# Cross-attention and six local-attention layers: centring on GpSimd, row products cut to 64x64, bias products and context means moved, one-column waits

## The chip, the cores and the metric

The kernel runs on one core of a Trainium2 chip. A core has TensorE (PE, with its weight loads shown apart as PEld), VectorE (DVE), ScalarE (ACT), GpSimd (POOL) and SyncE (SP), which issues DMAs. The metric is the device time of one execution in microseconds (us). TensorE has a clock of 2.4 GHz that can be granted at half, 1.2 GHz; the profile gives the granted share.

## The reference

```python
def xattn(q, k, v, ...):                     # q = layernorm(x), k = v = ctx; 64 x 64 x 128, 4 heads of 32
    ig = concat([q, k, v]) @ igate_kernel + igate_bias
    fg = concat([q, k, v]) @ fgate_kernel + fgate_bias
    cs = cumsum(log_sigmoid(fg), axis=2)
    log_D = where(tril, cs - cs^T, -inf) + ig^T
    max_log_D = max(log_D, axis=-1)
    C = (qh @ kh^T / sqrt(32)) * exp(log_D - max_log_D)
    n = maximum(abs(sum(C)), exp(-max_log_D))
    h = C / (n + 1e-6) @ vh                  # then normalised by head, times outnorm_scale

def ffn(x):                                  # q = layernorm(x1)
    for i in range(6):
        x = attn(shift_tokens(x), Wqkv[i]) + x       # 16 heads of 64, l2norm, rotary, windows of 32
        x = feed_forward(shift_tokens(x), ln, W1[i], b1[i], W2[i], b2[i]) + x
    return x

x = x + xattn(layernorm(x), ctx, ctx)
x = x + ffn(layernorm(x))
```

## The kernel before

All 64 sequences of 64 tokens stay in SBUF. The kernel has two parts, written by hand as one instruction stream for each engine with semaphores between them; the order in the code is the order of execution.

The first part works on 8 units of 512 tokens (8 sequences). **Stage A** normalises the tokens and makes the gates. For each unit u: DVE sums (x_sum, L1310), ACT takes the mean (L942), DVE centres (x_centre, L1322), ACT squares (L954), DVE sums the squares (x_variance, L1327), ACT makes the rate in two operations (L959, L961), POOL multiplies (x_norm, L381), PE transposes (norm_transposes, L558), ACT keeps the result (keep_norm, L972). PE also transposes the context (L545), which DVE keeps (keep_context, L1332), and makes gate products (L569, L570: 8 output rows of 512) that ACT keeps (L967) and PE transposes back (L577), and DVE adds the gates' bias (keep_gates, L1341). For the values, DVE sums the context by head (c_sum_of, L1316), ACT takes the mean (L948), POOL centres (centre_values, L375). Then a **scan** over all sequences on DVE and ACT, with transposes on PE (L709, L710). Then **mixing**: PE makes each unit's exponent of the decay matrix in PSUM (weight_rows: a causal product L605, a full 128x512 product with a row of the identity spread out, L608, and 32 products of 64x64, L613), scores (mixing_scores, L629) and values (mixed_values, L648). DVE, ACT and POOL normalise the result, add x and normalise again (POOL L389, L396, L404, L412), and PE transposes it (x1_transposes, L685; its copy is ACT L1062). POOL, ACT and DVE also prepare the first weights of the second part.

bias_products (L590) multiply a vector of each of the six layers with columns of that layer's first feed-forward weight, 12 MATMULs for a layer with one moving column; DVE adds the sums (add_biases, L1350 to L1354) and releases vec_ready. warm issues bf16 products whose output nobody reads.

The second part is 96 steps (16 a layer), each for one pair of 64x2 token groups, software-pipelined: step(k) does the projections of pair k (L673 to L675), the attention of k-1 and the feed-forward of k-2 to k-4, in loops over steps of a layer. On DVE the end of step(k) is rotary (L1480), squares' sums (L1467) and newton_ops (L1513 to L1532), nine operations that make rinv. POOL multiplies by rinv (L453) and PE transposes the product (L747). Two times a step PE issues carry_wait (L536), a tiny product with no reader that carries a semaphore wait, so that the 64 products of values (L795) behind it need none.

Of the kernel before, what the change touches and what calls it, by code (L numbers as in the profile page):

```python
# [68 lines left out]
def transformer_program(nc, x, ctx_in, wgate, bgate, outnorm, wqkv, qscale, kscale, wo, w1, w2, vec,  # L69
                        rot_c, band_c, causal_c, out):  # L70
    with ExitStack() as stack:
# [105 lines left out]
        shift_sums = SC[1][:, 448:448 + 6 * DEPTH]  # L177
# [10 lines left out]
        c_sum, c_mean, h_size, h_rate = stat16[0:2], stat16[2:4], stat16[4:6], stat16[6:8]  # L188
# [171 lines left out]
        def _(pool):  # L360
# [10 lines left out]

            def centre_values(u):

                pool.wait_ge(c_meaned, u + 1)
                gps.tensor_tensor(vst[:, 16 * u:16 * u + 16, 0:XD], g3(ctok[:, tiles(u)], XD), bc(c_mean[u % 2], XD),  # L375
                                  ALU.subtract).then_inc(c_centred, 1)
# [154 lines left out]
        def _(pe):  # L531
            mm = nc.tensor.matmul

            def carry_wait(col=0):

                mm(OT[0][:, col:col + 1], identb[:], identb[:, 0:1], start=True, stop=True)  # L536
# [11 lines left out]
            def warm(n):  # L548

                for k in range(n):  # L550
                    mm(OT[0], identb[:], identb[:].unsqueeze(1).broadcast_to([128, 4, 128]), start=True, stop=True)
# [42 lines left out]
            def weight_rows(u):  # L594
# [22 lines left out]
            def mixing_scores(u):  # L617
# [3 lines left out]
                if u == 0:  # L621
                    pe.wait_ge(gates_kept, 2 * UNITS)
# [29 lines left out]
            def project(p, a, u, first, L, *before, hoisted=False):  # L652
# [11 lines left out]
                if isinstance(p, int) and p == 0 and not hoisted:  # L664
# [4 lines left out]
                    if bk is SC[1]:  # L669
                        pe.wait_ge(vec_ready, 1)  # L670
# [20 lines left out]
            warm(10)  # L691
            for u in range(UNITS + 3):
                if unit(u):
                    context_transposes(u)
                if u == 0:
                    warm(6)
                if u == 1:
                    warm(4)
                if unit(u - 1):
                    norm_transposes(u - 1)  # L700
                if unit(u - 2):
                    gate_products(u - 2)
                if unit(u - 3):
                    gate_transposes(u - 3)

            bias_products(0, 2)
# [5 lines left out]
            bias_products(2, 3)  # L712
# [5 lines left out]
            for i in range(UNITS):  # L718
                weight_rows(i + 2)
                mixed_values(i)  # L720
# [12 lines left out]
            bias_products(3, DEPTH)  # L733
            x1_transposes(UNITS - 1)

            def transposes(p, a, u, *before):
# [4 lines left out]
                if ahead(p, a, u) and u == 0:  # L741
                    pe.wait_ge(x1_kept, UNITS)
                    pe.wait_ge(vec_ready, 1)
# [179 lines left out]
        def _(act):  # L923
# [20 lines left out]
            def c_mean_of(u):  # L944

                act.wait_ge(c_summed, u + 1)
                since(act, c_centred, u - 1)
                fn(c_mean[u % 2], c_sum[u % 2], ACT.Copy, scale=1.0 / XD).then_inc(c_meaned, 1)  # L948
# [25 lines left out]
            for u in range(UNITS + 2):  # L974
                if unit(u):
                    x_mean_of(u)
                    x_square(u)
                if unit(u - 1):
                    c_mean_of(u - 1)
                if unit(u):  # L980
                    x_rate(u)
                if unit(u - 1):
                    keep_norm(u - 1)
                if unit(u - 2):
                    keep_rows(u - 2)
# [305 lines left out]
        def _(dve):  # L1291
# [20 lines left out]
            def c_sum_of(u):  # L1312

                dve.wait_ge(ld_ctx[piece(u)], 16)
                since(dve, c_meaned, u - 1)
                v.tensor_reduce(c_sum[u % 2], g3(ctok[:, tiles(u)], XD), AX_X, ALU.add).then_inc(c_summed, 1)  # L1316

# [419 lines left out]
```

## Time and profile before

| | |
|---|---|
| median of 3 runs | 2904.12 us (2901.47 to 2907.11) |
| the profiled execution, its own time | 2906.13 us |
| its span | 2904.3 us, 106555 instructions |
| PE busy | 2803.0 us, 97% |
| PEld busy | 2284.4 us, 79% |
| DVE busy | 2644.7 us, 91% |
| ACT busy | 2307.3 us, 79% |
| POOL busy | 2361.8 us, 81% |
| mean granted clock | 0.988 |

The span is what the profiler saw of the program; the execution's own time has some 2 us around it. The stretches by the timeline: stage A to 51.9 us, scan to 56.8, mixing to 126.8, the tail of the first part to 150.3, the first steps to 178.4, and from there the loops, a step in about 28.2 us. PEclk is the granted clock as a share of full. A busy time is the sum over the instructions of a group; in brackets stands the idle time of the engine before them and what ended it. L12 is line 12 of the kernel. The PE rows hold several MATMULs (x4) and show the time from the first start to the last end; ends are modelled, so starts are the surer numbers.

### The profile page before, as it was taken

What the parts mean: (1) busy time and instruction counts of PE and PEld (TensorE: products, weight loads), DVE (VectorE), ACT (ScalarE), POOL (GpSimd) and SP (SyncE); (2) the same over time, 40 slices, a digit from 0 to 9 for tenths busy, and PEclk for the clock granted to TensorE, in tenths of its full rate; (3) what the DMA queues carried; (4) which work ended last, traced back from release to release, by engine and by line L of the source; (5) the groups of instructions that cost most, each with busy time, mean ns of one, the idle gap of its engine ahead of it and who ended that gap; (6) DMA issues with size and microseconds to landing.
All of it is one profiled execution on the core that took longest, in us unless ns stands there. A gap on an engine that the chain in (4) does not pass through costs nothing.

```text
span 2904.3 us, 106555 instructions
## 1 busy us (share of the span) xinstructions
PE 2803.0 (97%) x38735; PEld 2284.4 (79%) x38735; DVE 2644.7 (91%) x3955; ACT 2307.3 (79%) x4230; POOL 2361.8 (81%) x2207
## 2 busy tenths in 40 slices
PE   7889999999999999999999999999999999999998
PEld 3668888788888878888878888878888877888886
DVE  5589999999999999999999999989999999999995
ACT  3467888878888878888788888878888888888885
POOL 2678888888888888888888888888888888888883
PEclk8799999999999999999999999999999999999999
DMA  4000000000000000000000000000000000000001
GB/s 134 24 2 2 0 0 0 0 14 27 1 0 0 0 14 27 1 0 0 0 2 21 20 0 0 0 1 14 27 1 0 0 1 14 5 1 0 0 0 30
DMA packets 21369, 27.88 MB, mean 10 GB/s; under 512 B 4896, under 2 KB 18208, under 8 KB 20384
## 3 DMA queue, kind: packets, MB, share of 16 engines
q1 hardware_dynamic: 21152, 24.99, 2.7%
q8 instruction: 136, 2.23, 0.3%
q14 instruction: 81, 0.66, 0.1%
HBM read 22.89 MB, written 2.10 MB: 9 GB/s over the span
## 4 chain that ended last, share of the span: by engine, by line
PE 88%; issue 4%; DVE 4%; ACT 2%; POOL 2%; POOLq 0%; DVEq 0%; ACTq 0%
PE o L808 11%; PE s L764 7%; PE o L795 7%; PE o L747 6%; PE p L747 5%; PE s L777 5%; PE p L837 5%; PE p L673 5%; PE p L674 4%; PE p L675 4%; PE p L850 4%; PE s L837 3%; PE o L673 2%; PE o L674 2%; PE o L675 2%
## 5 line engine op out<-in xcount | busy, mean ns | idle before, releaser
L444 POOL TENSOR_TENSOR arena<-arena 128x512 f32<-128x512 f32 x768 | 974.8, 1286 | 56.5 <-POOL xs_lo L432 43.6
L453 POOL TENSOR_TENSOR arena<-arena,rinv 128x512 f32<-128x512 f32 x768 | 777.8, 1044 | 188.9 <-DVE rinv L1532 188.9
L1467 DVE TENSOR_REDUCE ss<-sq 128x8 f32<-128x512 f32 x768 | 498.5, 669 | 0.5 <-ACT sq L1094 0.5
L462 POOL TENSOR_TENSOR es<-es,sinv 128x1024 f32<-128x1024 f32 x192 | 365.2, 1902 | 115.3 <-DVE sinv L1573 108.0
L1122 ACT ACTIVATE es<-es 128x1024 f32<-128x1024 f32 x192 | 203.5, 1060 | 247.5 <-DVE es L1556 242.3
L808 PE MATMUL o<-oT,wo_s 128*128 128x256 f32 x1536 | 357.1, 385 | 0.0
L1480 DVE TENSOR_TENSOR arena<-p,tabs 128x1024 f32<-128x1024 f32 x288 | 350.2, 1216 | 7.1 <-ACT sq L1094 6.1
L1480 DVE TENSOR_TENSOR arena<-o,tabs 128x1024 f32<-128x1024 f32 x288 | 350.5, 1217 | 2.8 <-ACT sq L1094 2.2
L808 PEld LDWEIGHTS o<-oT,wo_s 128*128 128x128 f32 x1536 | 284.0, 190 | 41.2
L1547 DVE TENSOR_REDUCE smax<-s 128x16 f32<-128x1024 f32 x192 | 229.5, 1196 | 75.1 <-PE s L764 75.0
L673 PE MATMUL p<-w_hi,xs_hi 128*128 128x512 f32 x576 | 289.5, 503 | 1.8 <-ACT vt L1103 1.0
L1131 ACT COPY pT<-s 128x1024 f32<-128x1024 f32 x192 | 194.7, 1014 | 75.4 <-PE s L777 72.9
L747 PEld LDWEIGHTS p<-ident,arena 128*128 128x128 f32 x1536 | 192.1, 141 | 61.7 <-issue 4.1
L747 PE MATMUL p<-ident,arena 128*128 128x128 f32 x1536 | 231.6, 273 | 6.9 <-DVE arena L1480 4.2
L1480 DVE TENSOR_TENSOR arena<-t,tabs 128x1024 f32<-128x1024 f32 x192 | 233.8, 1218 | 4.3 <-ACT sq L1094 1.3
L747 PE MATMUL o<-ident,arena 128*128 128x128 f32 x1536 | 236.2, 276 | 1.5 <-ACT kT L1113 0.5
L1564 DVE TENSOR_REDUCE ssum<-es 128x16 f32<-128x1024 f32 x192 | 233.1, 1214 | 3.0 <-ACT es L1122 2.9
L1556 DVE TENSOR_TENSOR es<-s,smax 128x1024 f32<-128x1024 f32 x192 | 232.8, 1213 | 0.2
L764 PEld LDWEIGHTS s<-kT,qT 64*64 64x64 f32 x12288 | 196.6, 134 | 43.5 <-issue 43.5
L674 PE MATMUL p<-w_lo,xs_hi 128*128 128x512 f32 x576 | 229.2, 398 | 0.0
L675 PE MATMUL p<-w_hi,xs_lo 128*128 128x512 f32 x576 | 226.8, 394 | 0.0
L764 PE MATMUL s<-kT,qT 64*64 64x64 f32 x12288 | 223.0, 221 | 0.0
(235 smaller groups left out, 6809.0 us busy)
## 6 DMA issues: line engine op xcount, KB each, us to landing
w_raw<-in_wqkv SPq DMA_DIRECT2D x6, 1536.0 KB, 6.9
wo_s<-in_wo SPq DMA_DIRECT2D x6, 512.0 KB, 3.7
out_x<-xtok SPq DMA_DIRECT2D x8, 256.0 KB, 2.5
w_raw<-in_w SPq DMA_DIRECT2D x6, 341.0 KB, 4.0
xtok<-in_x SPq DMA_DIRECT2D x3, 512.0 KB, 7.1
arena<-in_ctx SPq DMA_DIRECT2D x3, 512.0 KB, 7.2
w_s<-in_w SPq DMA_DIRECT2D x6, 192.0 KB, 3.5
oT<-in_w SPq DMA_DIRECT2D x3, 341.0 KB, 5.6
```

The source lines that it names most:

```text
L444: gps.tensor_tensor(total, cosine, sine[:, :, ::-1, :], ALU.add).then_inc(add_done, 1)
L453: gps.tensor_tensor(g3(ad[:, c, :], DH), g3(ad[:, c, :], DH), bc(rinv[:, 8 * c:8 * c + 8], DH), ALU.mult).then_inc(rv_done, 1)
L462: gps.tensor_tensor(g3(es[:, a, :], S), g3(es[:, a, :], S), bc(sinv[:, a, :], S), ALU.mult).then_inc(pn_ready, 1)
L673: mm(bk[:], xh, wh, start=True, stop=False)
L674: mm(bk[:], xh, wl, start=False, stop=False)
L675: mm(bk[:], xl, wh, start=False, stop=True).then_inc(qkv_mm, 1)
L747: last = nc.tensor.transpose(bk[:, k * 128:(k + 1) * 128], ad[:, 4 * a + u, k * 128:(k + 1) * 128], ident[:])
L764: last = mm(SC[h][HALVES[x], c:c + 64], qT[HALVES[h], a, K, s * 64:s * 64 + 64], kT[HALVES[h], a, K, s * 64:s * 64 + 64], start=False, sto ...
L808: last = mm(WOB[:, 0:256], wo_s[:, k, :], oT[:, k, :], start=(k == 0), stop=(k == 7))
L1467: v.tensor_reduce(ss[:, 8 * c:8 * c + 8], g3(sq[:, u, :], DH), AX_X, ALU.add).then_inc(ss_red, 1)
L1480: tt(both, twice, table, ALU.mult).then_inc(rope_done, 1)
L1564: v.tensor_reduce(ssum[:, a, :], g3(es[:, a, :], S), AX_X, ALU.add).then_inc(e_sum, 1)
```

## The change

1. In stage A x_centre moves from DVE to POOL, and every engine's loop is written with the steps of a unit further apart. The context sums (c_sum_of) go behind, two after each of the last four keep_gates, into a buffer for all units; ACT takes the means in two operations and POOL centres the context after all its work on x.
2. In weight_rows 32 further 64x64 products take the place of the two full ones, each ahead of the existing product on the same quadrant.
3. bias_products: layers 0 to 4 go into stage A, layer 5 behind the scan's transposes; add_biases goes ahead of mixing on DVE. The wait for vec_ready moves to the first mixing_scores.
4. warm (six products) stands ahead of mixed_values of the last two units, and ahead of the last x1_transposes where bias products were.
5. carry_wait loads one column of identb and writes one element.
6. In a step's end on DVE the last rotary goes ahead of newton_ops.

```diff
@@ POOL
-            for u in range(UNITS + 1):
-                if unit(u):
-                    x_norm(u)
-                if unit(u - 1):
-                    centre_values(u - 1)
+                x_centre(u)
+                if unit(u - 1):
+                    x_norm(u - 1)
+            for u in range(UNITS):
+                centre_values(u)
@@ PE
-                mm(OT[0][:, col:col + 1], identb[:], identb[:, 0:1], start=True, stop=True)
+                mm(OT[0][0:1, col:col + 1], identb[:, 0:1], identb[:, 0:1], start=True, stop=True)
...
-                for h in range(2):
-                    chosen = ident[:, 64 * h + 8 * u:64 * h + 8 * u + 8].unsqueeze(2).broadcast_to([128, 8, 64])
-                    mm(TP[h][:, :], gro[:, 3, :], chosen, start=False, stop=True, skip_group_check=True)
                 for c in range(8):
                     for k in range(2):
                         for b in range(2):
                             r, o = 64 * k + 8 * u + c, c * 64
+                            mm(TP[k][HALVES[b], o:o + 64], gro[HALVES[k], 3, 64 * b:64 * b + 64],
+                               ident[HALVES[k], r:r + 1].broadcast_to([64, 64]), start=False, stop=True, skip_group_check=True)
...
                 weight_rows(i + 2)
+                if i >= UNITS - 2:
+                    pe.wait_ge(g_exp, UNITS)
+                    warm(6, TP[1])
                 mixed_values(i)
...
-            bias_products(3, DEPTH)
+            warm(6)
             x1_transposes(UNITS - 1)
@@ DVE
                 sum_squares(k, 1, 3)
+                rotary(k, 1, 3)
                 newton_ops(k)
-                rotary(k, 1, 3)
```

In the excerpts below a row is a line of the code (those of the kernel after are 7 to 12 higher), the operation, output<-inputs and the size. PE in stage A, from one unit's transposes of x (L558) over its gate products (L569, L570) to the scan's transposes (L709), before:

```order
36 L558 MATMUL p<-ident,sq 128x128 x4
37 L569 MATMUL s<-xT,fh 8x512
38 L570 MATMUL s<-kT,fh 8x512
39 L577 MATMUL o<-ident,arena 128x8 x4
40 L569 MATMUL s<-xT,fh 8x512
41 L570 MATMUL s<-kT,fh 8x512
42 L577 MATMUL o<-ident,arena 128x8 x8
43 L590 MATMUL s<-vecs_all,w_raw 128x1 x2
44 L590 MATMUL s<-vecs_all,w_raw 85x1
```

The same engine and place after (L569 are now the transposes of x, L580 and L581 the gate products, L601 the bias products):

```order
33 L569 MATMUL t<-ident,sq 128x128 x4
34 L601 MATMUL p<-vecs_all,w_raw 128x1 x2
35 L601 MATMUL p<-vecs_all,w_raw 85x1
36 L601 MATMUL p<-vecs_all,w_raw 128x1 x2
37 L601 MATMUL p<-vecs_all,w_raw 85x1
38 L601 MATMUL p<-vecs_all,pT 128x1 x2
39 L601 MATMUL p<-vecs_all,pT 85x1
40 L601 MATMUL p<-vecs_all,pT 128x1 x2
41 L601 MATMUL p<-vecs_all,pT 85x1
42 L580 MATMUL s<-xT,fh 8x512
43 L581 MATMUL s<-kT,fh 8x512
```

Bias products have moved from behind the last gate transposes to between the last units' transposes and gate products. DVE at the end of a step, before:

```order
149 L1467 TENSOR_REDUCE ss<-sq 128x8
150 L1513 TENSOR_SCALAR ss<-ss 128x64
151 L1517 TENSOR_SCALAR nwt<-ss 128x64
152 L1519 TENSOR_TENSOR nwt<-nwt 128x64
...
158 L1532 SCALAR_TENSOR_TENSOR rinv<-nwt 128x64
159 L1480 TENSOR_TENSOR arena<-p,tabs 128x2x512
160 L1480 TENSOR_TENSOR arena<-t,tabs 128x2x512
```

and after (L1491 is rotary, L1523 to L1542 are newton_ops):

```order
139 L1478 TENSOR_REDUCE ss<-sq 128x8
140 L1491 TENSOR_TENSOR arena<-p,tabs 128x2x512
141 L1523 TENSOR_SCALAR ss<-ss 128x64
142 L1527 TENSOR_SCALAR nwt<-ss 128x64
143 L1529 TENSOR_TENSOR nwt<-nwt 128x64
...
149 L1542 SCALAR_TENSOR_TENSOR rinv<-nwt 128x64
150 L1491 TENSOR_TENSOR arena<-t,tabs 128x2x512
```

The rotary that writes from p now stands ahead of the nine operations. PE in the tail of the first part, before (L685 are x1_transposes, L673 to L675 the first projections):

```order
370 L673 MATMUL p<-w_hi,xs_hi 128x512
371 L674 MATMUL p<-w_lo,xs_hi 128x512
372 L675 MATMUL p<-w_hi,xs_lo 128x512
373 L590 MATMUL s<-vecs_all,oT 128x1 x2
374 L590 MATMUL s<-vecs_all,oT 85x1
...
385 L685 MATMUL p<-ident,es 128x128 x4
```

and after:

```order
753 L682 MATMUL p<-w_hi,xs_hi 128x512
754 L683 MATMUL p<-w_lo,xs_hi 128x512
755 L684 MATMUL p<-w_hi,xs_lo 128x512
756 L562 MATMUL p<-identb 128x512 x6
757 L694 MATMUL p<-ident,es 128x128 x4
```

The 36 bias products of three layers are gone from here and six warm products stand in their place.

## Rows read from the trace of the kernel before

**Rows 1.** busy us (xcount) of PE PEld DVE ACT POOL by stretch; PEclk, DMA share, GB/s
```profile
0.00:51.90 51.90, 37.43 (x152) 15.22 (x152) 33.34 (x68) 20.74 (x57) 18.25 (x27) 0.90 0.64 187
...
126.80:150.30 23.50, 19.49 (x73) 16.98 (x73) 11.68 (x24) 7.84 (x20) 11.00 (x11) 0.57 0.00 1
...
1300.00:1328.20 28.20, 27.76 (x397) 23.03 (x388) 26.59 (x40) 23.35 (x43) 23.63 (x23) 1.00 0.00 0
```

**Rows 2.** timeline, two units of stage A: start, us, engine, line, tile
```profile
34.58 1.59 DVE L1322 TENSOR_TENSOR sq<-xtok,fh 128x512 f32<-128x512 f32 x1 [0.40 <-ACT fh L942]
...
34.58 1.05 POOL L375 TENSOR_TENSOR arena<-arena,fh 128x512 f32<-128x512 f32 x1
...
39.20 1.59 DVE L1322 TENSOR_TENSOR sq<-xtok,fh 128x512 f32<-128x512 f32 x1 [0.40 <-ACT fh L942]
```

**Rows 3.** timeline, PE and its weight loads in the same unit
```profile
35.26 1.02 PE L569 MATMUL s<-xT,fh 128*8 128x512 f32 x2
36.12 1.02 PE L570 MATMUL s<-kT,fh 128*8 128x512 f32 x2
...
35.26 0.10 PEld L569 LDWEIGHTS s<-xT,fh 128*8 128x8 f32 x2 [0.17 <-issue]
```

**Rows 4.** timeline of PE, bias products and the scan's first transpose
```profile
51.49 1.36 PE L590 MATMUL s<-vecs_all,w_raw 128*128 128x1 f32 x12
...
53.91 0.31 PE L709 MATMUL o<-ident,arena 128*128 128x128 f32 x1
```

**Rows 5.** timeline of PE, rows and values of a middle unit and the next rows
```profile
89.58 0.37 PE L605 MATMUL t<-causal_b,twin 64*128 64x512 bf16 x1 [0.29 <-ACT xT L1062]
89.91 1.12 PE L608 MATMUL t<-ident,arena 128*128 128x512 f32 x2
...
91.82 0.27 PE L613 MATMUL t<-arena,ident 64*64 64x64 f32 x2
...
92.80 2.02 PE L648 MATMUL o<-arena,vt 64*64 64x33 f32 x64
...
96.88 0.37 PE L605 MATMUL t<-causal_b,twin 64*128 64x512 bf16 x1 [0.52 <-ACT xT L1062]
```

**Rows 6.** timeline of PE, values of unit 6
```profile
114.43 3.63 PE L648 MATMUL o<-arena,vt 64*64 64x33 f32 x64 [3.47 <-DVE vt L1405]
```

**Rows 7.** timeline, tail of the first part
```profile
137.68 6.83 PE L590 MATMUL s<-vecs_all,oT 128*128 128x1 f32 x36
...
139.02 1.04 POOL L412 TENSOR_TENSOR es<-es,fh 128x512 f32<-128x512 f32 x1 [1.83 <-ACT fh L1055]
...
144.38 1.09 PE L685 MATMUL p<-ident,es 128*128 128x128 f32 x4
```

**Rows 8.** timeline of DVE, POOL and PE at a step's end
```profile
1310.52 1.27 DVE L1517 TENSOR_SCALAR nwt<-ss 128x64 int32<-128x64 int32 x1
...
1311.83 0.23 DVE L1519 TENSOR_TENSOR nwt<-nwt 128x64 f32<-128x64 f32 x1
...
1313.53 1.22 DVE L1480 TENSOR_TENSOR arena<-p,tabs 128x1024 f32<-128x1024 f32 x1
...
1310.45 1.29 POOL L444 TENSOR_TENSOR arena<-arena 128x512 f32<-128x512 f32 x1 [0.27 <-POOL xs_lo L432]
...
1313.79 3.05 POOL L453 TENSOR_TENSOR arena<-arena,rinv 128x512 f32<-128x512 f32 x3 [2.05 <-DVE rinv L1532]
...
1315.76 0.60 PE L747 MATMUL p<-ident,arena 128*128 128x128 f32 x4
```

**Rows 9.** timeline of PE and its loads around the waits L536 and a change of shape
```profile
1306.54 0.17 PE L536 MATMUL o<-identb 128*128 128x1 bf16 x1
1306.63 0.58 PE L795 MATMUL o<-pT,vt 64*64 64x64 f32 x24
...
1311.83 0.10 PEld L536 LDWEIGHTS o<-identb 128*128 128x128 bf16 x1 [0.46 <-issue]
...
1320.74 0.10 PEld L758 LDWEIGHTS s<-band,twin 64*128 64x128 bf16 x2 [0.17 <-issue]
```

More of the change, by code:

```diff
@@ L546, in context_transposes, with warm @@
                 last.then_inc(ct_mm, 1)
[L548 removed]
+            def warm(n, bank=P[1]):
                 for k in range(n):
[L551 removed]
+                    mm(bank[:], identb[:], identb[:].unsqueeze(1).broadcast_to([128, 4, 128]), start=True, stop=True)
             def norm_transposes(u):
@@ L690, in _ @@
             pe.wait_ge(small_ready, 1)
-            warm(10)
-            for u in range(UNITS + 3):
+            warm(10, T0)
+            for u in range(UNITS + 4):
                 if unit(u):
                     context_transposes(u)
[L695 to L698, printed above, removed]
-                if unit(u - 1):
-                    norm_transposes(u - 1)
-                if unit(u - 2):
-                    gate_products(u - 2)
-                if unit(u - 3):
-                    gate_transposes(u - 3)
-            bias_products(0, 2)
+                if u < 3:
+                    warm(4, T0)
+                if unit(u - 2):
+                    norm_transposes(u - 2)
+                if u == UNITS:
+                    pe.wait_ge(ct_kept, UNITS)
+                if u in (UNITS, UNITS + 1):
+                    bias_products(2 * (u - UNITS), 2 * (u - UNITS) + 2)
+                if unit(u - 3):
+                    gate_products(u - 3)
+                if u == UNITS + 2:
+                    bias_products(4, 5)
+                if unit(u - 4):
+                    gate_transposes(u - 4)
             pe.wait_ge(gates_kept, 2 * UNITS)
@@ L942, in x_mean_of, with c_mean_of @@
                 fn(x_mean[u % 2], x_sum[u % 2], ACT.Copy, scale=1.0 / D).then_inc(x_meaned, 1)
[L944 to L948, printed above, removed]
+            def c_mean_of(first, end):
+                act.wait_ge(c_summed, end)
+                cols = slice(16 * first, 16 * end)
+                fn(c_means[:, cols], c_means[:, cols], ACT.Copy, scale=1.0 / XD).then_inc(c_meaned, end - first)
             def x_square(u):
@@ L972, in keep_norm @@
                 nc.scalar.copy(xlT[u], TP[u % 2][:]).then_inc(xt_kept, 1)
-            for u in range(UNITS + 2):
+            for u in range(UNITS + 4):
                 if unit(u):
                     x_mean_of(u)
-                    x_square(u)
[L978 to L985, printed above, removed]
+                if unit(u - 1):
+                    x_rate(u - 1)
+                if unit(u - 2):
+                    keep_norm(u - 2)
+                if unit(u):
+                    x_square(u)
+                if unit(u - 3):
+                    keep_rows(u - 3)
+            for first in (0, 4):
+                c_mean_of(first, first + 4)
             act.wait_ge(scan_step, 1)
@@ L1357, in _ @@
             tt(wg_kv[:], wg[:, 1, :], wg[:, 2, :], ALU.add).then_inc(wkv_ready, 1)
-            for u in range(UNITS + 4):
+            for u in range(UNITS + 5):
                 if unit(u):
                     x_sum_of(u)
+                if unit(u - 1):
+                    x_variance(u - 1)
+                if unit(u):
                     keep_context(u)
-                    x_centre(u)
-                if unit(u - 1):
-                    c_sum_of(u - 1)
-                if unit(u - 4):
-                    keep_gates(u - 4)
-                if unit(u):
-                    x_variance(u)
+                if unit(u - 5):
+                    keep_gates(u - 5)
+                if u > UNITS:
+                    c_sum_of(2 * (u - UNITS - 1))
+                    c_sum_of(2 * (u - UNITS - 1) + 1)
                 if u == UNITS:
```

29 lines of the change are left out of this document (15 added, 14 removed).

## The prediction

> **What bounds the kernel now.** I read the table of busy times by stretch first, for the first part, its tail and one step of the long loop [rows 1]. In the loop TensorE (PE) is busy for 27.76 of a step's 28.20 us and the clock is full, so of 2904 us some 2700 can change only by work that PE no longer does or by PE waiting more. In the first part PE is busy for 37.4 of 51.9 us, and the clock is half in part of what follows. So I went through the timeline of every engine there, stage by stage, then through that of one step. Per-line shares of the whole span say little: the first part is 6% of it.
>
> **Stage A (normalising tokens, 0 to 51.9 us).** The eight units come at a period of 4.62 us, the distance of two successive centring rows of VectorE (DVE, L1322) [rows 2]. It is one chain, mean, centre, square, sum, rate, keep. The centring itself takes 1.59 us, beside GpSimd (POOL) centring context (L375, 1.05) [rows 2]. The change gives the centring to POOL, takes the context centring out and runs each engine one unit or more ahead, so that nobody waits for a chain within a unit. What is left as bound is PE's work per unit: four passes of the gate products, .43 each (35.26 to 36.12 for two) [rows 3], 1.72; twelve transposes at the .107 of a short MATMUL [rows 4], 1.28; and two changes of shape (the loader idles .17 at one, [rows 3], of which I count .1 as extra): 3.2 us. Eight units save 8 x (4.62 - 3.2) = 11.4, and the last units' gates, which ran after the chain at half clock, end 2 to 3 us sooner. Against it stand bias products of five layers, 12 MATMULs each (1.36 for a dozen, which is .107 apart) [rows 4], 5 x 1.28 = 6.4, two late context sums on DVE ahead of the scan (each over 512 columns, .65 as an estimate from L1480's 1.22 for 1024 [rows 8]; 1.3), and no gain on the first unit, which runs as before (+1.4 at 3.2 to 4.6). -11.4 - 2.5 + 6.4 + 1.3 = -6.2, and with that unit about -5. The clock was half for part of this stage (mean .90 [rows 1]) and may be so again, where gate products take twice as long, up to 1.7 more a unit; I take **-5**, range -7 to -2; the scan then starts at about 47 instead of 51.9. Context centring goes after all of it on POOL, 8 x 1.05 = 8.4 us; it lies beside the scan and the first rows, where POOL has no other work. If this cover were gone, mixed values would wait some 2 us.
>
> **Scan.** Its first transpose (L709, 53.91) stands behind 24 MATMULs of bias products that begin at 51.49 [rows 4]; they are gone from there. Between 0, if the operations of ACT and DVE ahead of it are as late, and -1.3, the last dozen, I take **-0.5**.
>
> **Mixing, rows.** The two full products (4 MATMULs) take 1.92 us from 89.91 to 91.82; the 64 small MATMULs behind end ahead of the values at 92.80 [rows 5], .93 for all, .058 for four, one on each quadrant. After, 128 small ones: 1.86 instead of 2.85 and one change of shape less, -1.0 per unit. The first three units stand on the path: -1.0, -1.0 and, for one at half clock, -1.4: **-3.4**. For units 3 to 7 the cycle is 7.30 us (89.58, 96.88, each behind a wait for the ACT copy of x1) [rows 5]; the rows' 1.0 lies on it, but POOL's own chain of the unit shares it, 5.9 us of work that I don't let shrink. The new period is then 6.5 (-.8 each, some lost to waits): **-3.7**, range -5 to -2.
>
> **Clock in the last two units.** Values of unit 6 take 3.63 us at half clock, those at full clock 2.02 [rows 5, 6]. Six warm products put ahead fill a wait of 3.47 us and may bring the clock up by then, for both of the last two: **-3.3**, range -3.3 to 0; the warm ones cost nothing, since they lie in that wait.
>
> **Tail.** The bias products of three layers run from 137.7 to 144.4 at half clock, and the last transposes start at 144.38, though their input was ready when POOL L412 ended at 140.06 (139.02 and 1.04) [rows 7]. The bias products are gone; the six warm products take 1.3 to 2.6 us and end before 140.3 (144.4 less 4.1). **-4.1**. Then the projects of the first step ran at half clock until 150.3 [rows 7, 1]: nine of their MATMULs would be .2 shorter with the clock up earlier: **-1.5**, range -2 to 0.
>
> **Swap in a step (DVE).** Rotary goes ahead of the nine small operations that make rinv, on which POOL L453 waits. Before, the second one, L1517, takes 1.27 though it has only 64 columns: it stands beside POOL L444 (1.29). POOL starts on rinv at 1313.79, three products in 3.05, so the first is out at 1314.8, and PE wants it at 1315.76: .93 us of slack [rows 8]. After, rotary (L1480, 1.22) takes the place beside POOL and L1517 runs without it, at the .23 of its neighbour L1519 [rows 8]. rinv comes 1.22 later and 1.04 earlier, about +.2, covered by the .93. In the loop **0**. DVE gains 1.0 per step and loses it waiting for ACT's squares; it was not the bound. Were L1517 to stay at 1.27, rinv would be 1.2 late and PE would wait .3 per step. In the first step and in the drain nothing covers it: **+0.8**.
>
> Sum of the first part: -5 -.5 -3.4 -3.7 -3.3 -4.1 -1.5 +.8 = -20.7.
>
> **One-column waits.** 192 of them, two per step. The columns of the moving operand were one already; what shrinks is the stationary tile, from 128 columns to one. Its load is hidden before the first (the MATMUL starts 1306.54, the next product at 1306.63, .09 for the whole) [rows 9]; so there is nothing to gain but .0 to .03. What the change adds is another tile shape between products. The rows show what this costs: where PE goes from 128*128 to 64*128 or to 128*8 the load waits .17 with "issue" as reason, [rows 3, 9], of which I count about .1 above the usual step from load to load. I put this at +.09 for the first of a step, which stands in dense work; the second comes behind a gap of .46 where PE has drained: 0. The following product is 64*64, a change of shape in both kernels. The bounds are -.03 x 192 = -6 (a third of the .09) and +.1 x 192 = +20; I take .09 x 96 = **+8.6**, as the nearest row is the change to few columns, 128*8.
> The Trainium skill, "TensorEngine Tiling (Array Packing)", section Key Properties, says that a change of the tiling mode drains the engine; the trace agrees (.17 idle at such places). By the page the wait is dearer after the change than before, the more the denser the work around it, which speaks against the change: up to the upper bound of the term instead of 8.6.
>
> **Net.** -20.7 + 8.6 = -12.1. The profiled execution took 2906.1, so after it 2894.0; it stands 2.0 above the median of 2904.1, so the median is **2892**.
>
> **The rivals.** *The waits cost nothing:* the row that speaks for it is the .46 gap, where a drained PE loses nothing; and the 1x1 output may count as the same shape. Then 2892 - 8.6 = 2883.4. Chance .2.
> *Small products in a row on one quadrant don't overlap and the clock stays half:* now each quadrant gets two passes of a product in a row; after, four in a row fall on one. If each of the 64 products then takes its own .058, rows cost 3.7 instead of 1.86 and are .85 longer than before: +2.5 for three units on the path and +1 for the others (the rest beside POOL's chain), where I had -7.1. With the clock half in the last units (+3.3) that is 2892 + 10.6 + 3.3 = 2906, no difference; with the clock up 2903. Chance .14.
> The same skill, "TensorE: Matmul & The Clock Gate", Part 3, has MATMULs start and end strictly in program order. By it rows would be slow as in this case; the trace speaks against it, where 64 MATMULs take .93 though the same quadrant comes twice in a row.
> *Slower, rinv late:* if L1517 or one of its neighbours still stands beside POOL (L444 starting later behind the longer PE step), rinv is over .93 later, and PE waits .3 per step before L747, 90 times, +27: 2892 + 27 = 2919. It decides from a delay of .93 on. For it speaks that POOL and DVE do collide at this place [rows 8]; against it that rotary now fills exactly that time. Chance .06.
>
> **Numbers.** Forecast .6 (2886 to 2900 by its terms: stage A and mixing -3 or +5, the waits -8 or +6), costless waits .2, no gain .14, slower .06. Range 2878 to 2905: below it only if the waits gain time as well, above it the slower rival and half of the no-gain case. 0.2%, 5.8 us, is about what a measurement of this kernel can tell from no change. Faster by more: .8; within: .14; slower: .06.
>
> **What would show it.** Scan start at 45 to 48 instead of 51.9, with PE the busy engine of stage A; 1.9 us from the first of the small products to the first of the values; period 6.5; values of units 6 and 7 in 2.0 at full clock; last transposes of x1 at about 124 (144.4 less the terms above it) with no bias products ahead. In a step: wait to next product .19 instead of .09 at the first place, unchanged at the second, and the step's period 28.3 for 28.2; rinv .2 later by DVE's rows, and PE L747 not waiting. Wrong would be a period that grew by more than .2, or a stage A that still shows 4.6 per unit.

## The result: slower by 0.35%, and the profile after

The changed kernel takes 2917.14 us (median, 2916.25 to 2922.68), beside it the kernel before 2906.99 us: a ratio of 1.0035, with an interval of 1.0025 to 1.0045. The forecast was 2892 us and a range up to 2905. Both are wrong, and the sign with them. The profiled execution has a span of 2915.0 us, 10.7 more than before, and the two traces show where this comes from. The table puts their difference together from marks in the PE rows (start of the causal products of unit 0, of the values of unit 6, of the last transposes of x1, of each second wait of a step). The column on the right is what the terms of the prediction give for the same stretch.

| stretch | before | after | difference | forecast |
|---|---|---|---|---|
| start to first causal product | 56.85 | 57.10 | +0.2 | -5.5 |
| to values of unit 6 | 57.58 | 58.77 | +1.2 | -7.1 |
| to last transposes of x1 | 29.95 | 23.52 | -6.4 | -7.4 |
| to first second wait of a step | 39.58 | 37.55 | -2.0 | -1.0 |
| 14 steps of layer 0 | 388.7 | 391.3 | +2.6 | +1.3 |
| 5 boundary steps between layers | 166.8 | 181.8 | +15.0 | +0.5 |
| 15 steps in each of layers 1 to 4, and 16 of layer 5 | 2133.9 | 2134.1 | +0.2 | +6.8 |
| drain | 30.84 | 30.83 | 0 | +0.3 |

The forecast looked for its gain in the first part, and 7.0 us of the 20.7 came. What it never spoke of is the **boundary step**: five times in the program the last step of a layer is followed by the first of the next. The first of them (31.7 us before, 32.2 after) has no jump back ahead of it. At the four between layers 1 to 5, where PE jumps back, this step took 33.2 to 34.0 us and now takes 36.7 to 37.9. The rows of PE there, before and after (start us, us, engine, line, output<-inputs, [idle before, what ended it]):

```profile
1026.17 1.16 PE L795 MATMUL o<-pT,vt 64*64 64x64 f32 x64
1031.16 0.79 PE L673 MATMUL t<-w_hi,xs_hi 128*128 128x512 f32 x1 [3.83 <-DVE arena L1480]
```

```profile
1022.30 1.16 PE L809 MATMUL o<-pT,vt 64*64 64x64 f32 x64
1030.64 0.79 PE L682 MATMUL t<-w_hi,xs_hi 128*128 128x512 f32 x1 [7.17 <-issue]
```

PE stands still 7.17 us for 3.83, and the releaser is "issue": no engine is waited for. (The releaser named before, DVE, is inferred; the line is the same place.) Both kernels stand there where PE jumps back to the start of its loop over layers. The records of PE's sequencer (register, branch and semaphore instructions, which the timeline leaves out: start us, us, instruction, line), and the start of the 16 KB packets on the queue of PE's instructions show why:

```
before                                      after
1027.13 0.04 ALU_OP          L911           1023.27 0.04 ALU_OP          L925
1027.23 3.46 COMPARE_BRANCH  L911           1023.36 3.85 COMPARE_BRANCH  L925
1030.74 0.06 FUSED_REGOPS    L911           1027.27 0.06 FUSED_REGOPS    L925
1030.86 0.04 FUSED_REGOPS    L660           1027.39 0.04 FUSED_REGOPS    L671
1030.96 0.05 EVENT_SEMAPHORE L661           1030.44 0.05 EVENT_SEMAPHORE L672
1031.07 0.04 FUSED_REGOPS    L305           1030.55 0.04 FUSED_REGOPS    L306
packets: 1028.2, 1031.5                     packets: 1024.8, 1028.1
```

The taken branch costs 3.3 to 3.9 us in every kernel that has this jump, while a block of 16 KB (256 instructions) is fetched. Before, PE then runs on. After, it executes two instructions and stops for another 3.05 us (2.8 to 3.6 at the four boundaries), while the next block is fetched. The theory: the jump now lands **two instructions ahead of a block's end**. The first part of the changed kernel has 1001 PE instructions more (960 for the small products, 40 for the warm ones, one wait), which moves the loop by 1001 modulo 256, that is 23 places back: from place 21 of a block to place 254. The Trainium skill, "Runtime: NRT & Kernel Launch", section Instruction fetch mechanics, says that instructions come in blocks of 16 KiB, 256 of them to a block, and that a taken branch to a page outside the window stops execution until the page is fetched. The traces agree and put 3.3 to 3.9 us to it; that a target near a block's end costs a second stop is what the rows above show.

Part of the longer boundary goes with the clock. Behind these four stops it is granted at half for 3.4, 3.4, 3.4 and 6.8 us before, and for 6.8, 10.2, 6.8 and 10.2 us after.

The rows of the first part after the change, where the terms of the forecast can be read. First stage A and the scan:

```profile
27.33 1.02 PE L580 MATMUL s<-xT,fh 128*8 128x512 f32 x2
...
30.51 1.02 PE L580 MATMUL s<-xT,fh 128*8 128x512 f32 x2
...
33.31 1.25 PE L601 MATMUL p<-vecs_all,w_raw 128*128 128x1 f32 x12
34.42 1.33 PE L601 MATMUL p<-vecs_all,pT 128*128 128x1 f32 x12
...
41.88 1.92 PE L581 MATMUL s<-kT,fh 128*8 128x512 f32 x2
...
47.54 0.66 PE L588 MATMUL o<-ident,arena 8*128 8x8 f32 x8
52.63 0.45 PE L721 MATMUL o<-ident,arena 128*128 128x128 f32 x1 [4.43 <-DVE arena L1387]
```

```profile
48.17 1.27 DVE L1330 TENSOR_REDUCE nwt<-arena 128x16 f32<-128x512 f32 x2
...
49.51 1.27 DVE L1330 TENSOR_REDUCE nwt<-arena 128x16 f32<-128x512 f32 x2
50.70 0.69 DVE L1385 SCALAR_TENSOR_TENSOR arena<-arena 128x128 f32<-128x128 f32 x1
...
53.79 1.76 DVE L1393 TENSOR_TENSOR_SCAN arena<-arena 128x64 f32<-128x64 f32 x2
```

```profile
47.17 8.22 POOL L385 TENSOR_TENSOR arena<-arena,nwt 128x512 f32<-128x512 f32 x8 [12.34 <-ACT nwt L962]
```

A unit of stage A takes 3.18 us (27.33 to 30.51) where it took 4.62 [rows 2], as forecast. Then DVE makes two pairs of context sums between PE's last gate transposes and the scan, the scan's first operation takes 0.69 us (0.29 before) and the scan proper 1.76 (before 0.47 for two), beside POOL's centring of context that runs from 47.17 to 55.4.

Mixing, one unit and the next after (the 128 small products left out), and the tail:

```profile
89.06 0.37 PE L616 MATMUL t<-causal_b,twin 64*128 64x512 bf16 x1 [0.63 <-ACT xT L1077]
...
92.01 0.89 PE L659 MATMUL o<-arena,vt 64*64 64x33 f32 x24 [0.28 <-issue]
93.88 1.36 PE L659 MATMUL o<-arena,vt 64*64 64x33 f32 x40 [0.98 <-issue]
95.17 0.66 PE L694 MATMUL t<-ident,es 128*128 128x128 f32 x4
97.30 0.58 PE L616 MATMUL t<-causal_b,twin 64*128 64x512 bf16 x1 [0.34 <-ACT xT L1077]
...
115.87 3.25 PE L659 MATMUL o<-arena,vt 64*64 64x33 f32 x64 [2.19 <-DVE vt L1416]
...
124.17 2.06 PE L659 MATMUL s<-arena,vt 64*64 64x33 f32 x64 [0.48 <-DVE vt L1416]
```

The cycle is 8.24 us (89.06 to 97.30), before 7.30 [rows 5]. The values, one row of 2.02 us before, are torn in two by a stop of 0.98 us for "issue". The packets on PE's instruction queue between 68 and 112 us, before and after:

```profile
q8 instruction: 9, 0.15, 1.4%
```

```profile
q8 instruction: 12, 0.20, 1.7%
```

After, they start 3.3 to 4.2 us apart (68.5, 72.3, 75.6, 79.8, 83.4, 87.5, 91.6, 95.5, ...), before 3.7 to 6.0. A fetch after a branch takes 3.3 us or more by the records above. If one in straight code takes as long, which no row shows, the next is asked for nearly as soon as one has come.

### The profile page after: what moved, and what is told of

Read it like the earlier page. It is cut to its first block, busy times and chain, and to the rows that moved or that the text cites. A ratio compares the mean times of both kernels' runs of the same rounds, so it can differ in the third digit from the quotient of the medians.

```text
span 2915.0 us, 107540 instructions
## 1 busy us (share of the span) xinstructions
PE 2812.0 (96%) x39235; PEld 2283.5 (78%) x39235; DVE 2560.2 (88%) x3947; ACT 2308.2 (79%) x4224; POOL 2367.1 (81%) x2215
## 4 chain that ended last, share of the span: by engine, by line
PE 84%; issue 5%; POOL 5%; DVE 3%; ACT 1%; POOLq 0%; DMA 0%; SPq 0%; ACTq 0%; DVEq 0%
PE o L822 11%; PE s L778 6%; PE o L809 6%; PE o L761 5%; PE p L761 5%; PE s L791 5%; PE p L851 5%; PE p L682 5%; PE p L683 4%; PE p L684 4%; PE p L864 4%; PE s L851 3%; PE t L682 2%; PE o L682 2%; PE o L683 2%
## 5 line engine op out<-in xcount | busy, mean ns | idle before, releaser
L1491 DVE TENSOR_TENSOR arena<-o,tabs 128x1024 f32<-128x1024 f32 x288 | 350.6, 1218 | 5.9 <-ACT sq L1109 5.0
L1491 DVE TENSOR_TENSOR arena<-p,tabs 128x1024 f32<-128x1024 f32 x288 | 349.8, 1215 | 4.2 <-ACT sq L1109 4.2
L1491 DVE TENSOR_TENSOR arena<-t,tabs 128x1024 f32<-128x1024 f32 x192 | 234.2, 1220 | 80.1 <-ACT sq L1109 79.9
L761 PEld LDWEIGHTS p<-ident,arena 128*128 128x128 f32 x1536 | 191.7, 142 | 64.5 <-issue 7.8
L809 PE MATMUL o<-pT,vt 64*64 64x64 f32 x12288 | 223.0, 221 | 0.0
```

Of the source, the lines that this page charges most:

```text
L761: last = nc.tensor.transpose(bk[:, k * 128:(k + 1) * 128], ad[:, 4 * a + u, k * 128:(k + 1) * 128], ident[:])
L809: last = mm(OT[s][HALVES[h], K * 64:K * 64 + 64], vt[HALVES[s], a, hd * DH:(hd + 1) * DH], pT[HALVES[s], a, c:c + 64], start=True, stop=True)
L1491: tt(both, twice, table, ALU.mult).then_inc(rope_done, 1)
```

## The experiments

Each kernel was run in rounds beside the kernel before, whose median was 2907 to 2909 us in the three sets. Ratios are against it, with 95% intervals. "Place" is the place in its block, of 0 to 255, on which the jump lands. It is anchored on the two instructions that PE executes in the changed kernel ahead of its second stop; the others follow from the number of PE records ahead of the loop.

| kernel | place | ratio to before | boundary steps (2nd to 5th) | 15 steps of a layer (1 to 4) |
|---|---|---|---|---|
| before | 21 | 1 | 33.2 to 34.0 | 421.7 to 422.1 |
| after | 254 | 1.0035 (1.0025 to 1.0045) | 36.7 to 37.9 | 421.8 to 422.0 |
| e1_after_pad4 | 6 | 0.9989 (0.9980 to 0.9998) | 34.3 to 34.6 | 421.8 |
| e2_before_shift | 253 | 1.0025 (1.0016 to 1.0035) | 36.6 to 37.2 | 420.6 to 420.7 |
| e3_after_wide | 254 | 1.0007 (0.9998 to 1.0016) | 36.7 to 37.6 | 420.7 to 420.8 |
| e4_before_onecol | 21 | 1.0017 (1.0008 to 1.0026) | 34.3 to 34.8 | 422.9 to 423.2 |
| f1_old_rows | 6 | 1.0001 (0.9992 to 1.0010) | 34.4 to 34.5 | 422.0 |
| f2_no_swap | 6 | 0.9982 (0.9973 to 0.9991) | 34.0 to 34.7 | 421.8 to 422.1 |
| f3_centre_after_scan | 6 | 0.9989 (0.9980 to 0.9998) | 34.3 to 34.6 | 421.8 to 422.1 |
| f4_old_rows_wide | 6 | 0.9978 (0.9969 to 0.9987) | 34.2 to 34.5 | 420.5 to 420.7 |
| g1_parts_kept | 6 | 0.9954 (0.9941 to 0.9968) | 34.0 to 34.8 | 420.4 to 420.6 |
| g2_unrolled_layers | none | 0.9972 (0.9961 to 0.9982) | 35.1 to 36.7 | 419.8 to 420.2 |
| g3_twenty_ahead | 236 | 1.0003 (0.9993 to 1.0012) | 34.2 to 34.6 | 421.9 to 422.1 |
| g4_before_bias | 34 | 0.9998 (0.9989 to 1.0007) | 33.9 to 35.0 | 420.3 to 420.5 |

**Is it the place of the code?** Two kernels move it without touching anything else.

```diff
             warm(10, T0)
+            pad(4)        # four products of one column, 8 instructions
```

> The changed kernel with four more one-column products at PE's start, that is 8 more PE instructions, nothing else. In the trace of the changed kernel PE stands still 7.2 us at each of four layer boundaries, before 3.8: after the jump back to the loop body PE executes two instructions and waits another 3.05 us, while a second 16 KB block of instructions is fetched. Theory P (placement): the jump lands 2 instructions ahead of the end of a 16 KB block; 8 instructions more move it behind the boundary, so the boundary step falls from 37.5 to 34.0 us, 4 x 3.5 = 14 us, and the time from 2917 to 2903 us. Theory W (the one-column wait, or the swap on DVE, lengthens the boundary): no change, 2917, boundary step 37.5.

Measured: 2905.79 us, 0.9989 of before, 0.0046 less than the changed kernel; the four boundary steps went from 149.6 to 137.8 us together, -11.9. Theory P holds, with 3.0 us a boundary rather than 3.5. Eight instructions in a program of thousands are worth 12 us. The second stop is gone:

```profile
1022.12 1.16 PE L815 MATMUL o<-pT,vt 64*64 64x64 f32 x64
1026.98 0.79 PE L687 MATMUL t<-w_hi,xs_hi 128*128 128x512 f32 x1 [3.70 <-issue]
```

```diff
-            warm(10)      # and warm(6), warm(4): 512 columns each
+            warm(70)      # and warm(42), warm(24): 73 columns each
```

> The kernel before, with its 20 warm products of 512 columns cut into 136 of 73 columns (about the same time, 232 PE instructions more), nothing else. By my count of instructions the jump at a layer boundary then lands 3 instructions ahead of the end of a block instead of 21 behind its start. Theory P: boundary step from 34.0 to 37.3 us or so, time 2907 + 14 = 2921 (within 3). Theory W: 34.0 and 2907, within 3 for the warm products.

Measured: 2914.99 us, 1.0025. The boundary steps rose from 135.2 to 147.8 together, and the sequencer stops exactly after three instructions (1028.90, 1029.02 and 1029.12, the next at 1032.21), as counted:

```profile
1024.14 1.16 PE L795 MATMUL o<-pT,vt 64*64 64x64 f32 x64
1032.31 0.79 PE L673 MATMUL t<-w_hi,xs_hi 128*128 128x512 f32 x1 [7.00 <-issue]
```

So the kernel before gets as slow as the changed one at this place without any of the change. The time rose by 7 and not 14: the steps inside the layers got shorter, 421.9 to 420.6 per 15. The place moves the inner loop too: at the back edge of its steps it is 1.63 to 1.68 us from the first of the 64 products of values to the second projection instead of 1.78, in this kernel and in all others but the two at place 21 (e4: 1.73). That is the second effect of placement, and it is the reason why the changed kernel's steps in the loop look unchanged: it gained about 1.2 a layer by its place and lost as much by the wait.

```diff
-            warm(10, T0)  # and three warm(4, T0): 512 columns each
+            small_warm(71, 72)  # and 24, 23, 23 of 86 columns
```

> The changed kernel with its 22 early warm products cut into 141 narrower ones (238 PE instructions more), so that the jump at a layer boundary lands 20 instructions ahead of a block's end instead of 2. Theory P with the second fetch asked for when execution restarts: the 20 instructions run while it is on its way, so the boundary step is shorter than the 37.5 of the changed kernel by what they take, 1 to 1.5 us: 36 to 36.5, time 2917 - 5 = 2912. Rival (the place in the block decides by yes or no only): 37.5 or 34.3.

Measured: 34.2 to 34.6, no second stop of the products; 2907.86 us. The expected 36 to 36.5 was wrong, the rival's figure was right, and the records show why without its yes or no. The sequencer does stop again: it has passed on exactly 20 instructions by 1029.59 and goes on at 1031.93, as the second packet, asked for at 1029.65, has come. But among the 20 are seven MATMULs at half clock, the last of which starts at 1032.11. So the stop is there, and work that was handed over already covers it. In the changed kernel, in e2 and here execution goes on 3.0 to 3.3 us after it restarted behind the branch; what counts is how much work the instructions ahead of the block's end hold. Between 3 and 20 ahead nothing was tried.

```diff
-            with pe.Fori(1, DEPTH) as L:
+            for L in range(1, DEPTH):
```

> g1_parts_kept with PE's loop over layers 1 to 5 written out in a row (its inner loops of 11 steps stay), so that PE never jumps back at a layer boundary and its next instructions can be fetched ahead. Theory P: what remains of PE's stop at a boundary (34.3 us there, of which 27.8 a usual step) is mostly the fetch after the jump; the boundary of layer 0, where PE falls through already, takes 31.7 to 32.2. So 4 x 2.3 = 9 us less than g1_parts_kept, 2886. Rival: the boundary is bound by the other engines, which jump too: no change.

Measured: 2897.7 us, slower than g1_parts_kept (2893.08) by 0.0018 (their intervals overlap by 0.0007, and the two profiled executions are even, 2892.9 and 2893.6), and boundary steps of 35.1 to 36.7 where I had 32. PE no longer stops after a jump, but others do:

```profile
1018.76 0.63 PE L768 MATMUL p<-ident,arena 128*128 128x128 f32 x4 [1.37 <-DVE arena L1498]
...
1022.01 0.63 PE L768 MATMUL p<-ident,arena 128*128 128x128 f32 x4 [0.78 <-POOL arena L463]
1024.92 0.70 PE L838 MATMUL t<-fx,centring 128*128 128x256 f32 x2 [2.28 <-DVE arena L1498]
```

```profile
1021.01 1.13 DVE L1636 TENSOR_TENSOR tabs<-rot_base,scales 128x256 f32<-128x256 f32 x1 [2.00 <-issue]
1023.42 0.15 DVE L1640 TENSOR_SCALAR gain<-vecs_all 128x1 f32 x1 [1.28 <-issue]
```

DVE waits 2.00 and 1.28 us for "issue" at its own boundary and PE for DVE. In g1 DVE has such stops at the same two places, 1.79 and 1.85 us, beside PE's own, which can have hidden them. Why the sum is larger than with the stop is open: I have not tried the other engines' loops written out.

**The one-column wait.**

```diff
-                mm(OT[0][0:1, col:col + 1], identb[:, 0:1], identb[:, 0:1], start=True, stop=True)
+                mm(OT[0][:, col:col + 1], identb[:], identb[:, 0:1], start=True, stop=True)
```

> The changed kernel with the old wait product (128 stationary columns, 128 outputs) and all else changed; the number of instructions is the same. Theory D (a change of tile shape drains PE, priced in the prediction): the stretch from the last L850 group to the wait falls from 1.388 to 1.296 us, 0.092 for each of 96 steps, -8.8 us: 2908. If the shorter loop edge of the changed kernel (1.30 against 1.54 us for the 64 values products at a loop's back edge) comes from the wait too, it returns and 66 x 0.15 = 9.9 is lost again: 2918. Rival: the wait costs nothing, 2917, if the 0.092 has another cause.

> The kernel before with the one-column wait alone. Theory D: +0.092 at the first wait of each step, none at the second, +8.8 us: 2907 to 2916, boundary steps unchanged at 34.0. If the loop's back edge is shortened by it, 66 x 0.15 less: about 2906. Rival: no difference in any pitch, 2907.

Measured: from the six L850 products to the wait 1.296 us with 128 columns and 1.388 with one, in both kernels (median of 96). In the changed kernel and in e3:

```profile
1015.23 1.46 PE L864 MATMUL p<-fh,w_s 128*128 128x256 f32 x6
1016.62 0.16 PE L547 MATMUL o<-identb 128*1 128x1 bf16 x1
1016.71 0.50 PE L809 MATMUL o<-pT,vt 64*64 64x64 f32 x17
```

```profile
1011.26 1.46 PE L864 MATMUL p<-fh,w_s 128*128 128x256 f32 x6
1012.56 0.17 PE L547 MATMUL o<-identb 128*128 128x1 bf16 x1
1012.66 1.16 PE L809 MATMUL o<-pT,vt 64*64 64x64 f32 x64
```

Theory D holds to 0.001 us, at the first wait of a step alone. 15 steps get 1.1 us longer (e4 against before, the changed kernel against e3; 1.4 in f1 against f4), so some 7 for the program; by the ratios 0.0017 (e4 against before) and 0.0028 (e3 against after), 4.9 and 8.1 us. The shorter back edge is not its doing: e3 keeps it, e4 doesn't get it.

**The small products of the rows.**

```diff
-                            mm(TP[k][HALVES[b], o:o + 64], gro[HALVES[k], 3, 64 * b:64 * b + 64],
-                               ident[HALVES[k], r:r + 1].broadcast_to([64, 64]), start=False, stop=True, skip_group_check=True)
+                for h in range(2):
+                    mm(TP[h][:, :], gro[:, 3, :], chosen, start=False, stop=True, skip_group_check=True)
```

> The changed kernel with the two full 128x512 products of a unit's rows back (960 PE instructions fewer in the first part), and its 22 early warm products cut into 122 narrower ones so that the jump at a layer boundary lands where it does in e1_after_pad4. Compare with e1_after_pad4 (2905.8). In the changed kernel the 128 small MATMULs of a unit take 2.0 us in some units and 3.1 to 3.4 in others, and fetches of 16 KB of PE instructions (256 of them) follow each other at 3.3 to 4.1 us there; a unit has 516 instructions, before some 396, and its period is 7.9 to 8.2 us, before 7.3. Theory F (fetching instructions bounds mixing): period back to 7.3 or less, and the first wait of the steps 3 to 5 us earlier than 171.4 us: 2902. Rival (my prediction: the small products win 1.0 us a unit): 4 to 7 us later, 2911.

> f1_old_rows with the old 128-column wait product too: the changed kernel's stage A, bias, warm and swap parts without the two that I now hold to cost time, at the good placement. If terms add: e1_after_pad4 2905.8, less 3 to 5 for the rows, less 1.15 us a layer or 7 for the wait, 2895, 0.45% under before. If the gain of the first part isn't kept, 2899.

Measured: f1 2909.18 us (1.0001) against 0.9989 of e1_after_pad4; f4 2902.21 (0.9978), half of the gain that I had added up (0.0045). From the first causal product to the values of unit 6 it is 57.3 us in both, and 57.1 in e1, 56.7 in e3, 58.8 in the changed kernel, 57.6 in before. So in these profiles **neither theory holds**: the small products don't win the 7.1 us of the forecast, and giving them up doesn't win 3 to 5. What theory F says of the period did come, 7.30 us in f1 (92.37, 99.67, 106.97). The other profiles widen the picture. With small products the same stretch is 57.6 (f2), 59.3 (f3), 60.1 (g3), 60.6 (g1) and 61.5 us (g2), so 56.7 to 61.5 in eight profiles; with the full products it is 57.3 to 58.0 in six. The long ones go with the clock. All begin the stretch at half clock; behind that it is at half again for 0 us in e3, 3.4 in e1, f2 and the changed kernel, 9.5 in f3, 10.2 in g3, 13.6 in g1 and 20.5 in g2, which is the order of their lengths, and for 0 to 3.4 us with the full products.

One unit takes 2.0 us for its 128 products where nothing holds them (105.57 to 107.6) and 3.1 to 3.4 where the next block isn't there; what the array gains, the fetch takes back. That the fetch bounds it is argued, not shown: it is read from the "issue" stops and the pace of the packets, which fall to one in 4.3 to 5.1 us in most of f1's mixing. No run shows what the small products would give with the code at hand. The 0.0012 by which f1 is behind e1 lie in stage A and the tail (scan at 53.5 against 52.6 us, values of unit 7 at half clock, 3.5 against 2.4), where f1 also has other warm products.

**The swap on DVE and the centring on POOL.**

```diff
                 sum_squares(k, 1, 3)
-                rotary(k, 1, 3)
                 newton_ops(k)
+                rotary(k, 1, 3)
```

> e1_after_pad4 with the order of before at the end of a DVE step (newton_ops ahead of the last rotary). Theory S0 (prediction): the steps' periods don't move (28.08 in the loop, 27.89 unrolled), only the first steps get faster by 0.5 to 1: 2905. Rival S+: the swap is what makes the second to fourth steps of layer 0 longer (26.86, 27.21 and 28.18 against 26.10, 26.67 and 27.63 us), so without it 1.9 us come back there: 2904. Rival S-: it shortens the loop's steps, whose period goes to 28.17, 60 x 0.09 = 5.4: 2911.

Measured: 2901.56 us, 0.9982 against 0.9989, which the intervals don't part. The trace does in part: layer 0 takes 390.0 instead of 391.0, the steps of later layers are equal (28.09 and 28.08), and from the last transposes of x1 to the first L747 group it is 13.5 instead of 13.9. The swap costs about 1.4 us at the start and nothing in the loop. The rest of the distance in this profile, 3.6 us by the scan's start, goes with the clock: between 12 and 46 us it is at half for 3.4 us here and for 10.2 us in e1.

```diff
+            pool.wait_ge(scan_step, 10)
             for u in range(UNITS):
                 centre_values(u)
```

> e1_after_pad4 with one wait more: POOL starts the eight centrings of context (8.2 us) only when the scan is over on DVE. In the changed kernel they run beside the scan, where DVE's scan operation takes 1.76 instead of 0.47 us for two and its first operation 0.69 instead of 0.29. Theory C (POOL and DVE get in each other's way): both go back to their old length, causal products of unit 0 start at 55.4 instead of 57.1 us, 1.7 earlier; centring is still done before values of unit 0 want it (69). The first wait of the steps comes 1 to 1.7 us earlier, if nothing behind absorbs it: 2904.5. Rival: scan operations stay long, no gain: 2906.

Measured in the trace, as theory C says:

```profile
53.49 0.29 DVE L1392 SCALAR_TENSOR_TENSOR arena<-arena 128x128 f32<-128x128 f32 x1
...
56.19 0.47 DVE L1400 TENSOR_TENSOR_SCAN arena<-arena 128x64 f32<-128x64 f32 x2
...
58.04 8.09 POOL L385 TENSOR_TENSOR arena<-arena,nwt 128x512 f32<-128x512 f32 x8 [23.65 <-DVE arena L1410]
```

From the scan's first operation to the causal products it is 4.7 us instead of 6.4. The time, 2904.89 us and 0.9989, doesn't show it: 1.7 us is less than the interval, and mixing was 2 us longer in this profile.

**The bias products alone, in the kernel before.**

> The kernel before with the bias part alone: bias products of layers 0 to 4 in stage A, of layer 5 behind the scan's transposes, add_biases ahead of mixing, and six warm products ahead of the last transposes of x1. Prediction's term: the last transposes of x1 start 4.1 us earlier against the start of mixing (before: 56.8 to 144.4, so 83.5 instead of 87.6 us), and the first steps' projections at full clock give 1.5 more. In stage A PE has 1.2 us idle a unit, so 5 x 1.28 us of bias products cost 2 to 4 us there. Net -2 to -4, 0.9990 of before. Rival (the clock, not the bias products, makes the tail): 86 us or more, and no gain in sum.

Measured: 2906.47 us, 0.9998. The tail came out as forecast, 83.6 us from the first causal product to the last transposes of x1 (83.5 expected, 87.5 before). But the rival, that the clock makes the tail, holds for most of it. e4_before_onecol leaves the bias products where they were and has 84.8 us, because in its profile the clock was up when they ran, 3.95 us for the 36 instead of 6.83 [rows 7]:

```profile
138.52 3.95 PE L590 MATMUL s<-vecs_all,oT 128*128 128x1 f32 x36
142.33 1.09 PE L685 MATMUL p<-ident,es 128*128 128x128 f32 x4
```

Between the last two transposes of x1 it is 10.17 us before, 7.10 in e4 and 5.74 in the changed kernel. So some 3 of the 4.4 us are clock and 1.4 the bias products at full clock. Stage A lost far more, since a unit without slack got 24 products, at half clock (scan at 64.5 against 51.9):

```profile
45.34 2.29 PE L590 MATMUL p<-vecs_all,w_raw 128*128 128x1 f32 x12
47.49 2.42 PE L590 MATMUL p<-vecs_all,pT 128*128 128x1 f32 x12
```

In the changed kernel a dozen takes 1.25 us at the same place. There the faster stage A seems to pay for them; no run has that stage without them. The kernel's sum is even with the help of its place, 34, which gives the faster back edge, 1.5 us in 15 steps.

**The parts that pay, together.**

> e1_after_pad4 with three parts: the old 128-column wait product, the old order at the end of a DVE step, and POOL's centring of context after the scan (as in f3_centre_after_scan). By the runs so far: e1_after_pad4 is at 0.9989 of before, the wide wait gives 1.15 us a layer back (0.0024), no swap 0.0005 to 0.001, the centring up to 0.0006: 0.9955 of before, about 2895. If only noise stood behind the last two: 0.9965.

Measured: 2893.08 us, 0.9954 (0.9941 to 0.9968), as expected: stage A, bias, warm and small products of the change, the old wait and the old order on DVE, POOL's centring behind the scan, and eight instructions of padding. It beats both kernels. What each part gives in it, and whether the small products give anything, the sum doesn't show.

## Why the prediction was wrong, point by point

- **The step that is missing.** "In the loop ... of 2904 us some 2700 can change only by work that PE no longer does or by PE waiting more": true, but the instruction stream wasn't on the list of what PE waits for. The stop of 3.83 us at each boundary stood in the trace of before, and the prediction has no term for it, so it stands at nothing. But it depends on the number of instructions ahead of the loop, which the change alters by 1001. It is +15 us at the boundaries, where 0.5 was forecast; e1 takes 12 of them away, and e2 puts 12.6 into the kernel before. Of the 22.8 us between the forecast (-12.1) and the measured difference of the spans (+10.7) this is 14.5; the rows give 8.3, the start with the scan 5.7, layer 0 1.3, and the loops take 6.6 off.
- **Luck in the sum.** Without the second stop, e1 is at 0.9989 of before, 2901 us where before is 2904, within the stated range. That would not have made the prediction right: rows and stage A missed by 14 us together, and the shorter back edge, of which it knew nothing, gave back nearly all that the waits cost.
- **Stage A**, -5 forecast: the period came out (3.18 against 3.2), the sum didn't. The gate products of the last unit start 4.35 us earlier (48.60 and 44.25) where the terms up to there make 7.4 (11.4 less 1.4 for the first unit, plus 2.5, less 5.1 for four layers of bias products). What lacks is mostly the 2.5 for "the last units' gates, which ran after the chain at half clock": they run at half clock again, which lasts from 41.3 to 44.7. Behind them come 1.3 of bias products and two pairs of context sums where I counted one, so that the scan starts only 1.2 earlier (50.70), and then 1.4 of DVE's scan beside POOL: +0.2 with the scan (-5.5). The second step that failed is "it lies beside the scan and the first rows, where POOL has no other work": the cover was named, what POOL does to DVE in it was not, although [rows 2] has the price of just that, 1.59 us for a centring.
- **Rows**, -7.1 forecast, +1.2 measured, -0.9 to +3.9 in the other profiles with small products. "128 small ones: 1.86" is about right where nothing holds them (2.0). The rival that I gave for the case (no overlap on one quadrant) has the right sign and the wrong reason: the products overlap, 128 MATMULs in 2.0 us and not in 3.7, and by the "issue" stops the instructions come too late.
- **Clock**, -3.3 forecast: unit 7 went to 2.06, unit 6 stayed at 3.25. Half of it.
- **Tail**, -4.1 and -1.5 forecast: 4.4 less between the last two transposes of x1, 2.0 behind them. The numbers came; that they are worth so much hangs on the half clock of this place before, and with the clock up, as in e4, the first is 1.4.
- **Swap**, +0.8 forecast and 0 in the loop: about 1.4 and 0. Right in the loop, half a microsecond short at the start; the slow rival, rinv late by over 0.93, would have made each step 0.3 longer and didn't come.
- **Waits**, +8.6 forecast: +0.092 as priced, 15 steps 1.1 longer, about 7. Right, and hidden in the steps' sum by the faster back edge.

So what was priced from rows of the same operation held (wait, swap, period of stage A), and what failed were the things that operations share: the fetch of code, the clock, and whatever POOL and DVE hold each other up by.

## What to carry to other kernels

A kernel with loops over more code than an engine keeps has a term that no row of the timeline names: the place of each jump's target in its 16 KB block. Look for idle time with releaser "issue" behind a loop's edge, count how many instructions a change puts ahead of the loop, and try one padded version before judging the change; here 8 tiny instructions were worth as much as any part of it. And replacing a few long products by many short ones can move the bound from the array to the instruction stream. Here 256 instructions came in 3.3 to 4.2 us and hold 128 MATMULs, which at 15 ns each take 1.9; the six kernels with two full products in place of the small ones took 57.3 to 58.0 us where the eight with them took 56.7 to 61.5.

## What the runs showed of the hardware that was not expected

- A taken branch of PE to code that was left long ago: 3.3 to 3.9 us; another 2.8 to 3.6 if the target is 2 or 3 instructions ahead of the block's end; nothing more if it is 20 ahead and those hold 3 us of products.
- The back edge of an inner loop of some 800 PE instructions: 1.78 or 1.63 to 1.68 us for the same products, by the code's place alone. What in the place decides was not tried.
- Of 16 KB blocks in straight code full of 64x64 products one starts every 3.3 to 4.2 us, and PE stops for up to 0.98 us between products that wait for nobody.
- Two scans on DVE took 1.76 us beside POOL's centring and 0.47 without it.
- The same code of stage A began the scan at 48.6 to 53.5 us in different profiles, with the clock at half in different places; a first part's term of 2 us can't be read from one profile.
